# Gate and up projections of a gated MLP by seven block products in place of eight, with streamed weights

## What was changed

Stage g takes the tokens in 4 groups of 1024. The K = 1024 features are halved (2 x 512), the 1024 tokens are halved (2 x 512), and the hidden features go in pairs of 128-blocks. So one step `n` (a gate pair or an up pair, 24 steps to a group, 96 in all) is a 2x2 by 2x2 block product. It was 8 block products of 4 matmuls each; it is now the seven of Winograd's form, 28 matmuls. The sums of activation blocks ("planes", `yp`) are made once per group by VectorE (`g_planes`). The sums and differences of weight blocks are made by VectorE at each step (`g_combine`, in bf16). Three of the four result blocks are put together by VectorE from a PSUM bank and an f32 copy that ScalarE took from another (`g_c12`, `g_c22`, `g_c21`). The fourth stays in PSUM.

The weights no longer stay in SBUF: each step's block set (128 x 2048, int32 in memory, bf16 in SBUF) comes by one DMA of GpSimd's queue into one of 4 buffers, four times over for the four groups. The host lays them out so that a partition's 2048 values stand in a row. Of the four products silu(gate) * up, one stays on VectorE; three go to GpSimd from f32 tiles in SBUF. The down weights are loaded in 8 parts during the first 16 steps. The casts, transposes and planes of the first group are made in stage p.

```diff
-    wg_h = dram("wg", [D, HH], I32, IN)
-    wu_h = dram("wu", [D, HH], I32, IN)
+    wg_h = dram("wg", [HC // 2, 128, 2048], I32, IN)
+    wu_h = dram("wu", [HC // 2, 128, 2048], I32, IN)
...
+    NG = T // 1024
+    NT = T // 128
+    NW = 2 * (HC // 2)
+    NB = NG * NW
+    def abank(n):
+        return bank[n % 4]
+    BB = bank[4]
+    def cbank(n):
+        return bank[5 + n % 2]
+    def g_load(e, n):
+        if n >= 4:
+            e.wait_ge(G_mm, done(n - 4, 4))
+        h, u = (wg_h, wu_h)[n % 2], n % NW // 2
+        e.dma_start(ws[n % 4][:, 0:4, :].rearrange("p b x -> p (b x)"), h[u]
+                    ).then_inc(G_ld[n % 4], 16)
+    def g_combine(e, n):
+        w = ws[n % 4]
+        e.wait_ge(G_ld[n % 4], 16 * (n // 4 + 1))
+        e.tensor_tensor(w[:, 4:6, :], w[:, 0:2, :], w[:, 2:4, :], ALU.add).then_inc(G_wc, 1)
+        e.tensor_tensor(w[:, 6, :], w[:, 1, :], w[:, 2, :], ALU.add).then_inc(G_wc, 1)
+        e.wait_ge(G_wc, 3 * n + 2)
+        e.tensor_tensor(w[:, 0:4:3, :], w[:, 0:3:2, :], w[:, 1:4:2, :], ALU.subtract
+                        ).then_inc(G_wc, 1)
...
+    def g_h_pool(e, n):
+        j, u = n // 2, n % NW // 2
+        s, c = sg[j % 2], cp[n % 2]
+        if n >= NW and n % NW == 1:
+            e.wait_ge(G_dn, 16 * (n // NW))
+        e.wait_ge(G_21, n + 1)
+        e.wait_ge(G_sg, 4 * j + 1)
+        e.tensor_tensor(hb[2 * u + 1][:, 0:512], c[0], s[0], ALU.mult).then_inc(G_hb, 1)
+        e.wait_ge(G_12, n + 1)
+        e.wait_ge(G_sg, 4 * j + 2)
+        e.tensor_tensor(hb[2 * u][:, 512:1024], c[1], s[1], ALU.mult).then_inc(G_hb, 1)
+        e.wait_ge(G_22, n + 1)
+        e.wait_ge(G_sg, 4 * j + 3)
+        e.tensor_tensor(hb[2 * u + 1][:, 512:1024], c[2], s[2], ALU.mult).then_inc(G_hb, 1)
+    def g_product(e, n, out, wj, yj, first):
+        w = ws[n % 4]
+        for c in range(4):
+            ins = e.matmul(out, w[:, wj, 128 * c:128 * c + 128], yp[:, yj + c, :],
+                           start=(first and c == 0), stop=(c == 3),
+                           skip_group_check=True)
+        ins.then_inc(G_mm, 1)
+    def g_p6(e, n):
+        e.wait_ge(G_wc, 3 * n + 3)
...
+        g_product(e, n, abank(n), 2, YZ6, True)
+    def g_p2(e, n):
+        if n >= 2:
+            e.wait_ge(G_22, n - 1)
+        g_product(e, n, cbank(n), 1, YB, True)
+    def g_p1(e, n):
+        e.wait_ge(G_q6, n + 1)
+        g_product(e, n, abank(n), 6, YZ1, False)
+    def g_p7(e, n):
+        if n >= 1:
+            e.wait_ge(G_21, n)
...
+        g_product(e, n, BB, 3, YB21, True)
+    def g_p3(e, n):
+        e.wait_ge(G_u2, n + 1)
+        g_product(e, n, abank(n), 4, YB12, False)
+    def g_p5(e, n):
+        e.wait_ge(G_p2, n + 1)
+        g_product(e, n, cbank(n), 5, YB22, False)
+    def g_p4(e, n):
+        e.wait_ge(G_12, n + 1)
+        g_product(e, n, abank(n), 0, YZ4, False)
...
     def g_tensor(e):                       # one group, steps after the first
+            for n in range(n0 + 1, n0 + NW):
+                g_p6(e, n)
+                g_p3(e, n - 1)
+                g_p2(e, n)
+                g_p5(e, n - 1)
+                g_p1(e, n)
+                g_p4(e, n - 1)
+                g_p7(e, n)
...
     def g_gpsimd(e):                       # one group
+            for m in range(1, NW + 1):
+                p = NW * i + m - 1
+                if p % 2 == 1:
+                    g_h_pool(e, p)
+                if p + 4 < NB:
+                    g_load(e, p + 4)
...
     def g_scalar(e):                       # one group
+                if m < NW:
+                    g_q6_copy(e, n)        # PSUM -> f32, after P6
+                if gate:
+                    g_silu(e, n - 1, 0)
+                if m < NW:
+                    g_p2_copy(e, n)        # PSUM -> f32, after P2
+                if gate:
+                    g_silu(e, n - 1, 1)
+                if m < NW:
+                    g_u2_copy(e, n)        # PSUM -> f32, after P1
+                if gate:
+                    g_silu(e, n - 1, 2)
+                    g_silu(e, n - 1, 3)
...
+    def g_c22(e, n):                       # g_c12 and g_c21 are alike
+        c = cp[n % 2][2]
+        e.wait_ge(G_mm, done(n, 5))
+        e.wait_ge(G_u2, n + 1)
+        e.scalar_tensor_tensor(c, cbank(n), -1.0, c, ALU.mult, ALU.add).then_inc(G_22, 1)
...
     def g_vector(e):                       # one group
+            for m in range(NW + 1):
+                n = NW * i + m
+                if m >= 1:
+                    g_c12(e, n - 1)
+                    g_c22(e, n - 1)
+                elif i >= 1:
+                    g_apply(e, 8 * i - 1)
+                if m < NW and n + 1 < NB:
+                    g_combine(e, n + 1)
+                if m >= 1 and (n - 1) % 2 == 1:
+                    g_h(e, n - 1)
+                if m < NW:
+                    g_c21(e, n)
```

More of the change, by code:

```diff
@@ L1218, in p_gpsimd @@
             s = q % 2
[L1219 to L1224, removed]
+            if q in (20, 22, 24, 26):
+                g_load(e, (q - 20) // 2)
             e.wait_ge(P_v, 6 * q + 6)
@@ L1250, in p_tensor @@
             for oh in range(2):
[L1251 to L1254, removed]
+                if oh == 1 and q < 10:
+                    if q == 2:
+                        e.wait_ge(P_id, 1)
+                    g_transpose(e, q - 2)
                 e.wait_ge(P_v, 6 * (q - 2) + oh + 2)
@@ L1281, in p_vector @@
                             ALU.mult).then_inc(P_ap, 1)
+            if q == 12:
+                g_planes(e, 0)
+            if q == 29:
+                g_combine(e, 0)
     def ln_stats(e, y, s, own, own0):
@@ L1298, in p_scalar @@
             s = q % 2
[L1299 to L1306, removed]
             e.wait_ge(P_ap, q + 1)
+            if q < 8:
+                g_cast(e, q)
             e.dma_start(y1_tm[128 * q:128 * q + 128, :], y1q[s]).then_inc(P_to[s], 16)
-    wd_sb = bf16v(Z0, HC, 1024)
@@ L1312, in build @@
[L1312 to L1320, removed]
@@ L1340, in g_cast @@
[L1340 to L1350, removed]
+            if 2 <= q < 10:
+                g_evac(e, q - 2)
+    hb = [bf16v(Z0 + 512 * g, 1024) for g in range(HC)]
@@ new lines, in build @@
+    yr = [f32v(Z0 + 12288 + 1024 * q, 1024) for q in range(4)]
+    yp = bf16v(Y0, 7 * 4, 512)
+    YB, YB21, YB12, YB22, YZ4, YZ6, YZ1 = (4 * j for j in range(7))
+    ws = [bf16v(Y0 + 7168 + 1792 * j, 7, 512) for j in range(4)]
+    cp = [[f32v(Y0 + 14336 + 1536 * j + 512 * a, 512) for a in range(3)] for j in range(2)]
+    sg = [[bf16v(Y0 + 17408 + 1024 * j + 256 * a, 512) for a in range(4)] for j in range(2)]
+    yc = [bf16v(Y0 + 19456 + 512 * j, 1024) for j in range(2)]
+    wd_sb = bf16v(Y0 + 20480, HC, 1024)
@@ new lines, in build @@
+    ct = [f32v(X0 + 9216 + 1024 * j, 1024) for j in range(2)]
+    G_ld, G_wc, G_wd = sems("G_ld", 4), sem("G_wc"), sem("G_wd")
+    G_t, G_r, G_o = sems("G_t", 2), sems("G_r", 4), sems("G_o", 4)
+    G_c, G_tp, G_yf, G_z = (sem("G_" + n) for n in ("c", "tp", "yf", "z"))
+    G_mm, G_q6, G_p2, G_u2 = (sem("G_" + n) for n in ("mm", "q6", "p2", "u2"))
+    G_12, G_22, G_21 = (sem("G_" + n) for n in ("12", "22", "21"))
+    G_sg, G_ha, G_hb = (sem("G_" + n) for n in ("sg", "ha", "hb"))
+    G_dn, G_v, G_pl, G_ap = (sem("G_" + n) for n in ("dn", "v", "pl", "ap"))
@@ new lines, in build, with done @@
+    NG = T // 1024
+    NT = T // 128
+    NW = 2 * (HC // 2)
+    NB = NG * NW
+    def done(n, p):
+        i, m = n // NW, n % NW
+        before = 7 * NW * i
+        if p in (6, 2, 1, 7):
+            k = (6, 2, 1, 7).index(p)
+            return before + (k + 1 if m == 0 else 4 + 7 * (m - 1) + (1, 3, 5, 7)[k])
+        k = (3, 5, 4).index(p)
+        return before + 4 + 7 * m + (k + 1 if m == NW - 1 else (2, 4, 6)[k])
+    def abank(n):
[3 more added lines that the diff above has]
+        return bank[5 + n % 2]
@@ new lines, in build, with a_free, g_wd_load @@
+    DB = (bank[4], bank[0], bank[1])
+    def a_free(e, n):
+        if n >= 4 and n % 2 == 0:
+            e.wait_ge(G_sg, 4 * ((n - 4) // 2) + 4)
+        elif n >= 4:
+            e.wait_ge(G_ha, (n - 4) // 2 + 1)
+    def g_load(e, n):
[4 more added lines that the diff above has]
+                    ).then_inc(G_ld[n % 4], 16)
+    def g_wd_load(e, j):
+        e.dma_start(wd_sb[:, 3 * j:3 * j + 3, :], wd_h.rearrange("(c p) o -> p c o", p=128)[
+            :, 3 * j:3 * j + 3, :]).then_inc(G_wd, 16)
@@ L1352, in tp_bank, with g_cast @@
+    def g_cast(e, k):
+        if k >= 8:
+            e.wait_ge(G_t[k % 2], 16 * ((k - 8) // 2 + 1))
+        if k >= 2:
+            e.wait_ge(G_tp, k - 1)
+        src = ct[k % 2] if k >= 8 else y1q[k % 2]
+        e.activation(yc[k % 2], src, AF.Copy).then_inc(G_c, 1)
     def tp_bank(k):
-        return bank[4 + k if k < 4 else 7].bitcast(BF16)
+        return bank[4 + k % 4 if k < 8 else 7].bitcast(BF16)
     def g_transpose(e, k):
-        if k >= 4:
-            e.wait_ge(G_yf, k)
+        e.wait_ge(G_c, k + 1)
```

(188 more changed lines are left out.)

114 lines of the change are left out of this document (47 added, 67 removed).

## The computation

```python
x = _layernorm(x + attn_layer(x, ...))         # "y1" below: 4096 x 1024 per core
wg, wu, wd = w_gate / 127, w_up / 127, w_down / 127   # int32 in -127..127
gate = einsum('bsd,hd->bsh', x, wg)            # 1024 -> 3072
up   = einsum('bsd,hd->bsh', x, wu)            # 1024 -> 3072
h    = silu(gate) * up
x = _layernorm(x + einsum('bsh,dh->bsd', h, wd))      # 3072 -> 1024
```

## Where the time went without the edit

| | before |
|---|---|
| time, median of 3 (lowest, highest) | 2651.32 us (2647.12, 2753.4) |
| profiled execution: slowest core, fastest core | 2659.4 us, 2631.0 us |
| busy over the whole span: TensorE, VectorE, ScalarE, GpSimd | 95%, 49%, 33%, 10% |
| stage g of that execution, 1651 to 2657 us (1006 us): TensorE busy | 1000.12 us |
| the same stretch: VectorE, ScalarE, GpSimd busy | 246.63, 171.10, 34.30 us |
| the same stretch: DMA engines' busy share, rate | 0.19, 57 GB/s |
| mean granted TensorE clock, all cores | 0.987 to 0.990 of full speed |

### Profiler output for the unedited kernel

The page is one execution under the profiler, slowest core; times in us unless marked ns, Lnnn a source line. Parts: engine busy times, 40 slices in busy tenths (PEclk is TensorE's granted clock), DMA queues, the critical chain, the costliest instruction groups (busy, mean ns, idle before and its releaser), DMA issues.

```text
span 2659.4 us, 40599 instructions; the slowest of 8 cores (2631.0 to 2659.4 us)
## 1 busy us (share of the span) xinstructions
PE 2538.8 (95%) x14080; PEld 1377.8 (52%) x14080; DVE 1292.4 (49%) x1824; ACT 890.1 (33%) x1292; POOL 265.2 (10%) x574
## 2 busy tenths in 40 slices
PE   5999996799999999999999999999999999999998
PEld 2444443576767777774444444444444444444443
DVE  5888983678787877322544444121222222222222
ACT  5566643566667666540000001111111112121110
POOL 2131221111111110100101111000000000000000
PEclk8999998899999999999999999999999999999999
DMA  9677879565565555578998885720202020101010
GB/s 197 216 226 236 252 221 234 169 202 185 180 206 192 209 188 189 148 178 232 253 244 229 228 257 140 142 87 9 88 14 82 17 79 25 71 25 71 33 48 32
DMA packets 250603, 401.16 MB, mean 151 GB/s; under 512 B 12832, under 2 KB 129568, under 8 KB 250400
## 3 DMA queue, kind: packets, MB, share of 16 engines
q1 hardware_dynamic: 176592, 262.22, 31.0%
q0 software_dynamic: 37520, 46.14, 11.8%
q10 hardware_dynamic: 36288, 90.19, 9.2%
HBM read 293.65 MB, written 150.99 MB: 167 GB/s over the span
## 4 chain that ended last, share of the span: by engine, by line
PE 70%; DVE 10%; DMA 9%; issue 5%; ACT 3%; SPq 1%; ACTq 1%; DVEq 0%; POOL 0%; POOLq 0%
PE psum L1427 25%; PE psum L1257 14%; PE psum L1440 12%; PE psum L901 7%; PE psum L489 6%; DMA arena<-x 5%; DVE arena L261 2%; DMA arena<-w_d 2%; DVE arena L976 2%; DVE arena L267 2%; DVE arena L992 1%; DMA w_d<-arena 1%; PE psum L940 1%; DVE arena L984 1%; PE psum L475 1%
## 5 line engine op out<-in xcount | busy, mean ns | idle before, releaser
L1427 PE MATMUL psum<-arena 128*128 128x512 bf16 x3072 | 664.5, 379 | 2.4 <-DVE arena L1476 2.4
L901 PE MATMUL psum<-arena 128*128 128x256 bf16 x4096 | 462.9, 273 | 35.9 <-DVE arena L976 35.9
L1427 PEld LDWEIGHTS psum<-arena 128*128 128x128 bf16 x3072 | 300.5, 98 | 365.1 <-issue 2.9
L901 PEld LDWEIGHTS psum<-arena 128*128 128x128 bf16 x4096 | 400.1, 98 | 89.9 <-issue 40.3
L1257 PE MATMUL psum<-arena 128*128 128x512 bf16 x1920 | 416.9, 380 | 6.4 <-DVE arena L1274 6.2
L1476 DVE SCALAR_TENSOR_TENSOR arena<-psum,arena 128x512 bf16<-128x512 f32 x192 | 132.7, 691 | 506.5 <-PE psum L1427 503.9
L489 PE MATMUL psum<-arena 128*128 128x512 bf16 x1536 | 349.9, 384 | 21.1 <-ACT arena L661 14.4
L1440 PE MATMUL psum<-arena 128*128 128x512 bf16 x1536 | 337.4, 379 | 0.0
L1456 ACT ACTIVATE arena<-psum 128x512 bf16<-128x512 f32 x192 | 114.5, 597 | 628.5 <-PE psum L1427 628.5
L1257 PEld LDWEIGHTS psum<-arena 128*128 128x128 bf16 x1920 | 188.0, 98 | 234.9 <-issue 10.3
L489 PEld LDWEIGHTS psum<-arena 128*128 128x128 bf16 x1536 | 151.4, 99 | 196.4 <-issue 34.5
(11 more groups left out here) (101 smaller groups left out, 1964.9 us busy)
## 6 DMA issues: line engine op xcount, KB each, us to landing
w_d<-arena SPq DMA_DIRECT2D x96, 512.0 KB, 5.4
arena<-w_d SPq DMA_DIRECT2D x64, 768.0 KB, 5.7
arena<-x SPq DMA_DIRECT2D x68, 512.0 KB, 8.1
fk_d<-arena ACTq DMA_DIRECT2D x128, 256.0 KB, 3.4
arena<-fk_d SPq DMA_DIRECT2D x32, 1024.0 KB, 8.8
arena<-y_tm SPq DMA_DIRECT2D x64, 512.0 KB, 6.1
x_tm<-arena ACTq DMA_DIRECT2D x32, 512.0 KB, 2.9
arena<-x_tm SPq DMA_DIRECT2D x32, 512.0 KB, 9.1
```

What stands on the lines that cost most here:

```text
L901: ins = e.matmul(fkb[2 * (g % 2) + j // 2][:, :, j % 2, :], fwk_sb[g][:, kc, j * 128:j * 128 + 128], mk2[i % 2][:, kc, :], start=(kc == 0) ...
L1427: ins = e.matmul(bank[2 * (n % 2) + w], wt, yf[:, kc, :], start=(kc == 0), stop=(kc == DC - 1))
```

## Forecast, written ahead of the run

Prediction: TensorE bounds stage g before the change; afterwards a loop through VectorE slightly exceeds a step. 2651 - 83 (matmuls) + 38 (loop) + 10 (GpSimd) + 8 (streaming) = 2624 us, range 2572 to 2695 us.

## Measured

The edit cost 0.63% of the run time.

The changed kernel takes 2667.95 us (median of 10 runs, 2665.68 to 2671.89); the kernel before takes 2651.91 us beside it. The ratio is 1.0063, 95% interval 1.005 to 1.0077: slower by about 17 us. TensorE has 384 matmuls less to do, and the kernel still got longer.

The account below looks back on a forecast made before the run.

Parts of the forecast that it names:

- 83 us saved by 384 fewer matmuls: Stage g on TensorE: one product in eight goes, 384 of 3072 matmuls 0.216 us apart, saving 83 us.
- The loop, 0.4 us a step, 38 us: Stage g: P5, c22, three weight sums, next P6 take about 6.45 us, 0.4 over a step; 38 us in 96 steps.
- the restart of TensorE: Last part of the loop through VectorE in stage g: about 0.2 us to restart TensorE after the sums.
- The pace of the sums: VectorE's three weight sums per step in stage g: lower bound about 2.0 us, less some overlap, taken as 1.8 us.
- GpSimd's collision, 10 us: Stage g: GpSimd's products start when the weight sums do, in every second step, and may delay them; 10 us allowed.
- Streaming the weights, 8 us: First group of stage g: 12 MB of bf16 beside 6 MB of down weights is close; 8 us allowed, nothing later.
- ScalarE has room: ScalarE was said to have room; no time was added for it.
- The strongest way to slower: Stage g: weight sums run at the f32 pace, a step takes 7.6 us or more; about 2718 us in all.

Follow-up runs that it names:

- the variant with the late product: Changed kernel with GpSimd's third product of a step pair started only after that step's weight sums: 2626.22 us, ratio 0.9916 to the kernel before.

## Review

### Why the kernel got slower: the prediction's steps, one by one

The forecast was 2624 us (1.0% faster), with a range of 2572 to 2695 us. The measured 2667.95 us lies in the range, but on the other side of the kernel before: 1.0063 (1.005 to 1.0077), slower by about 17 us. The change acts as intended on TensorE and pays for it in waits.

**The main cause.** The gate and up part is no longer bound by TensorE but by a loop through VectorE: the fourth product of a step, `g_c22` (VectorE's operation that puts a result block together from it), three weight sums, the first product of the next step. GpSimd's product of the silu and the up block holds up the second of these sums in every second step. A pair of steps (each 28 matmuls, seven products of four) takes 13.88 us, where its 56 matmuls need 12.10: 44 such pairs lose 1.78 us each, 78 us, nearly all of the 83 us that the missing matmuls save. The waits at the group starts and at the entry to the stage then make the kernel slower than before. With the sums made earlier, the group starts filled and GpSimd's products kept behind the sums, and not one operation less, the same seven-product form takes 2579.0 us, 0.9728 of the kernel before (0.9699 to 0.9756).

**83 us saved by 384 fewer matmuls: right.** They still follow each other 0.216 us apart inside a step (28 in 6.20 us with the last one's tail). With the three repairs together the kernel is 71 us under the kernel before.

**The loop, 0.4 us a step, 38 us: right.** The forecast saw that VectorE makes the next step's sums only behind `g_c22`, that this needs the step's fourth product, and that the next step needs the sums. Its 6.45 us for a step compares with 6.46 us in the steps without a GpSimd product beside the sums (6.20 us of matmuls and 0.26 us idle). Its terms as listed add up to 6.41 us; the small difference is the restart of TensorE, put at 0.2 us and measured as 0.26. It counted 96 steps, and the loop stands before 88: 36 us in place of 38. The pace of the sums, taken as the lower bound of two rows, held: 0.68, 0.42 and 0.69 us, which overlap to 1.81 us together, against the 1.8 forecast. The Trainium skill (VectorE: DVE Perf Modes, the perf-mode tier table) gives a bf16 tensor_tensor in SBUF twice the f32 rate; the trace agrees, 0.68 us for 1024 elements against 1.23 us for an f32 operation of the same size. With the sums merely moved ahead of `g_c12` and `g_c22`, VectorE's work being unchanged, the kernel took 2598.5 us, 70 us less than the changed kernel: the loop and most of the next item went with it.

**GpSimd's collision, 10 us: the step that failed.** The forecast saw that GpSimd's products start together with the sums in every second step, and allowed 10 us. The collision is not a small slowing: the sum waits for nearly the whole product. It takes 1.38 us where it takes 0.42 us alone, 44 times, and all of the 0.96 us goes to TensorE, since the sums close the loop: 42 us by the trace. With only that product (and the weight load behind it) started after the sums, and all else left, every sum took 0.42 us, the pair 12.93 us, and the kernel 2626.2 us (0.9916, 0.9884 to 0.9949 of the kernel before), 42 us less. That is a gain over the kernel before, so without this term the sign would have been the one forecast. The Trainium skill (SBUF — State Buffer, "SBUF: two separate sides") describes the pair of SBUF ports that VectorE and GpSimd share as an exclusive lock: the instruction that comes first keeps it to its end, and a VectorE operation with two SBUF inputs takes part in it. By that rule the collision costs up to the whole product, 1.15 us, and not a share of it; the trace agrees in both directions: the sum that is issued second, at 1910.73, ends 0.28 us after the product, and the product, begun in the middle of the first sum, took 1.41 us in place of 1.16.

**Streaming the weights, 8 us: it cost nothing.** The blocks land in 5.1 us (median) and no sum of the changed kernel waits for one. In the variant with all repairs, which wants them a part of a step earlier, VectorE waited 10.4 us in all.

**What the forecast left out.** At three group starts TensorE waits 3.35 us, since the sums for the second step are queued behind the last tile's normalization; with these sums made earlier alone, the kernel took 2656.9 us, 11 us less, and stage g 16 us less: 10 us of idle time, and the rest from the granted clock, which no longer fell. At the entry to stage g TensorE waits 7.0 us for ScalarE, where it waited 2.4 us before; no run takes this wait away. Only "ScalarE has room" was said of it, which is true of the busy time and not of the order of its work. In the repaired variant this wait is more than half of the idle time that is left.

The account for stage g (from its first gate and up matmul to the end), against the kernel before: -83 for the matmuls, +36 for the loop, +42 for the product beside the sums, +16 for three group starts, +5 for the entry, about +2 for the lower clock behind the entry (0.83 on average from 1630 to 1650 us, where the kernel before had 1.00) and +2 from the last matmul to the end (10.5 us against 8.3). That is +20, where stage g measures +21 (1039.2 against 1018.2 us, median of the cores). The whole kernel is only about 17 us slower; the stages ahead of stage g end at times that differ by over 20 us between the cores, and the few us between the two figures are not resolved.

The strongest way to slower in the forecast, sums at the f32 pace and 7.6 us a step, did not happen: the steps are 6.46 and 7.42 us, and the second is long for another reason. (At 1.23 us per 1024 elements the 2560 elements of a step's sums take 3.1 us, not the 3.2 that the forecast used; nothing hangs on it.)

### What to carry to other kernels

When matmuls are taken out in exchange for work on VectorE, count the chain from the product that an operation needs to the product that needs the operation, and compare it with a step; here each engine had room (VectorE 54% busy) and the order of VectorE's queue still cost 36 us, 78 us with the collision that it exposed. Work whose inputs are ready early, like sums of weights, goes into the queue ahead of what waits for TensorE. A GpSimd operation that reads SBUF beside a VectorE operation with two SBUF inputs is to be priced as a full wait on whichever comes second, and one semaphore wait that puts it into VectorE's other time removes the cost: 42 us here. What such a collision costs the kernel hangs on the slack of the operation that is held up: with the sums moved ahead of `g_c12` and `g_c22` it came as often, and TensorE lost about 3 us to it.

### What the runs showed of the hardware that was not expected

- A GpSimd product of 128x512 (f32 and bf16 in, bf16 out) takes 1.15 us alone. Beside it, a VectorE operation with one input in PSUM and one in SBUF kept its time: in the variant with the late product one ran at 1770.42 for 0.68 us, inside the product from 1770.05 to 1771.21, and in no trace did one of them take over 0.693 us. Of the operations around the collision only those with both inputs in SBUF became longer.
- After an idle time of 3.35 us at a group start, the granted clock in the slowest core of the changed kernel was 0.57, 0.65 and 0.50 on average over the next 4 or 5 us. Where the matmuls are 0.43 us apart it is the lower of the two levels (1.2 GHz of 2.4). It does not follow every such gap: over the 8 cores of the changed kernel it fell behind 18 of 24, and in the variant with the late product, with the same three gaps of 3.35 us, the 28 matmuls behind them took 6.20, 7.52 and 9.06 us in the slowest core. With the gaps filled it fell at none of 24. What decides between the gaps stays open; it is worth 0 to 3 us a gap.

```profile
1885.41 6.20 PE L1489 MATMUL psum<-arena 128*128 128x512 bf16 x28 [3.35 <-DVE arena L1364]
```

```profile
2376.49 9.06 PE L1489 MATMUL psum<-arena 128*128 128x512 bf16 x28 [3.35 <-DVE arena L1364]
```

The first line is the first group start of the variant with the late product, the second the third one: the same work, 2.9 us apart in length.
